# Edge sort of a graph network on one Trainium2 core: one-hot matmuls in bf16 with the fields in three parts, and the slots' bounds spread by TensorE

## The chip, the cores and the metric

The kernel runs on 1 core of one Trainium2 chip. The metric is device time in microseconds. Three runs of the kernel before gave 3521.5, 3522.25 and 3524.93 us, median 3522.25. TensorE's clock has two levels, 1.2 and 2.4 GHz; the profile shows which share of the full one was granted (0.865 on average).

## What is computed

Two graph layers, a feed-forward layer on selected rows and a mixture of experts run one after the other over 6250 nodes of width 256. The part that matters here is the list of 100,000 edges, which comes sorted by its target and must be grouped for both graph layers:

```python
def _L0_gnn_ref(x, A_indices, A_values, A_shape, W, bias, gamma, beta):
    h = jnp.einsum('nd,df->nf', x, W)
    row, col = (A_indices[0], A_indices[1])
    gathered = A_values[:, None] * h[col]
    agg = jax.ops.segment_sum(gathered, row, num_segments=A_shape)
...
edge_index = jnp.stack([src, dst])
x = x + _L0_gnn_ref(_layernorm(x, axis=-1), edge_index, edge_weight, 6250, ...)
x = x + _L0_ffn_ref(_layernorm(x, axis=-1)[None], ...)[0]
...
```

`row` is `src`, `col` is `dst`. So messages are summed by source node. The kernel sorts the edges by tiles of 128 source nodes (49 tiles) into a table of records in DRAM, once; both graph layers then walk that table.

## The kernel before

The first block of the program is the sort. The edges lie on 125 partitions with 800 columns (`EP`, `EJ`). They are taken in 40 groups (`NG`) of 20 columns (`GC`), so 2500 edges a group. For each group:

- `rank` (L633 to L639, TensorE) multiplies the tiles' one-hot table `hot` by `ranker`; `read_slots` (L528, VectorE) reduces the result from PSUM to a slot number for each edge.
- For each pair of groups VectorE splits the slot number into a row (0 to 127) and a column (0 to 23) and makes the columns' one-hots `to_column` (L543). For each group it multiplies them by the two fields of the edge, `code` (target and local node) and `w_e` (weight), into `value` (L548), and makes the rows' one-hots `to_row` in four pieces (L554).
- TensorE permutes with 20 fp32 matmuls (L661): `value` is stationary, 48 columns, `to_row` moves, 128 columns. The result, 48 x 128, is copied by ScalarE to `across` (L576), turned by TensorE (`turn`, L641) and copied by ScalarE to `rec` (L580), two deep. TensorE turns group g-1 behind the matmuls of group g.
- GpSimd scatters `rec` in three indirect DMAs to the table in DRAM (`scatter`, L360 to L370). A group's scatter waits until the one of the group before has landed; the copy to `rec` waits for the scatter of two groups before (L578).

Every fifth group VectorE also spreads the bounds of the next five groups' runs (`spread_edges`, L467) and, two groups later, works out their places (`place_runs`, L474). From group 9 on ScalarE normalises two tiles of x in each group (L589), and SP stores them (L332).

Behind the last group `order_slots` (L491) works out on VectorE, for the 832 slots, six values each: rank, tile, ring, lower bound, upper bound and first row. TensorE turns them (L670), ScalarE copies them (L592), SP stores all six to DRAM (L334), and then loads the three rows of bounds back, broadcast to all partitions (L338). VectorE compares them with the partition number into `in_slot` and `chunk_hot` (L523 to L526). The block ends when every scatter, store and load is done; then SP loads the sorted table (`rows`, L719) and the first graph layer starts.

All order is written out by hand: each engine has its own program, with semaphores between them. `s(...)` waits for an instruction's end before the next one of VectorE is issued.

Of the kernel before, what the change touches and what calls it, by code (L numbers as in the profile page):

```python
# [9 lines left out]
I32 = mybir.dt.int32  # L10
# [81 lines left out]
def build(nc, x, src, dst, edge_weight, g0_w, g0_bias, g0_gamma, g0_beta, f0_wr_in, f0_br, f0_w1, f0_b1_in, f0_w2, f0_b2_in,  # L92
# [5 lines left out]
    slot_map = dram("slot_map", (6 * SLOT_COLUMNS, P), I32)  # L98
    slot_rank_row, slot_tile_row, slot_ring_row, slot_lo_row, slot_hi_row, slot_row_row = (
        slot_map[f * SLOT_COLUMNS:(f + 1) * SLOT_COLUMNS, :].rearrange("k p -> (k p)")[0:SLOTS] for f in range(6))  # L100
# [6 lines left out]
    with ctx:  # L107
# [103 lines left out]
        with ExitStack() as scope, nc.Block() as block:  # L211
            here = lambda name, shape, dt=F32: sb(name, shape, dt, scope)
            early = -(-(nc.sbuf_base + 18 * 4 * D) // 32) * 32
            at_early = lambda name, shape, dt, before: nc.alloc_sbuf_tensor_at(name, shape, dt, offset=early + 4 * before)
            slot_bounds = at_early("slot_bounds", [P, 3, SLOTS], I32, 0)
# [4 lines left out]
            src_i = here("src_i", [P, EJ], I32)  # L220
            dst_i = here("dst_i", [P, EJ], I32)
            fields = here("fields", [P, 2, EJ])
            code, w_e = fields[:, 0, :], fields[:, 1, :]
            tile_b = here("tile_b", [P, EJ], BF16)
# [5 lines left out]
            ranker, ranker_f = here("ranker", [P, P], BF16), here("ranker_f", [P, P])  # L230
# [7 lines left out]
            base_hi, base_lo = (of[:].bitcast(BF16)[:, 0:EJ] for of in (src_i, dst_i))  # L238
# [10 lines left out]
            slot_rows = here("slot_rows", [6 * SLOT_COLUMNS, P], I32)  # L249
# [5 lines left out]
            over = here("over", [P, EJ])  # L255
            passed = over[:, 0:SLOT_COLUMNS * NT].rearrange("p (k t) -> p k t", t=NT)
# [4 lines left out]
            slot_i, row_i, high_i, column_i = (here(w, [P, 2, GC], I32) for w in ("slot_i", "row_i", "high_i", "column_i"))  # L261
# [3 lines left out]
            across = here("across", [2 * SLOT_C, 2, P])  # L265
            rec = here("rec", [P, 2, RUNS_D, RUN, 2])
# [4 lines left out]
            small_i = value[:].rearrange("p u j f c -> p (u j f c)").bitcast(I32)[:, 0:2 * P + NBLK * NG]  # L271
            zero = to_row[:].rearrange("p u j q -> p (u j q)")
# [15 lines left out]
            map_moved, map_in, bounds_in = sem("map_moved"), sem("map_in"), sem("slot_bounds_in")  # L288
# [5 lines left out]
            permuted, across_kept, turned, rec_kept = (sem(w) for w in ("permuted", "across_kept", "records_turned", "rec_kept"))  # L294
# [3 lines left out]
            ROW_PIECES, STATS_PER, XN_FROM, XN_PER = 4, 7, 9, 2  # L298
# [10 lines left out]
            def sums_of(u):  # L309
                return psum[0:2 * SLOT_C, 5 + u, 0:P]  # L310
# [6 lines left out]
            def _(sp):  # L317
# [16 lines left out]
                sp.dma_start(slot_map, slot_rows[:]).then_inc(map_moved, 16)  # L334
# [15 lines left out]
            def _(pool):  # L350
# [9 lines left out]
                def scatter(g):  # L360
                    if g % EG == 0:
                        pool.wait_ge(placed, g // EG + 1)
                    pool.wait_ge(rec_kept, g + 1)
                    if g >= 1:
                        pool.wait_ge(scattered[(g - 1) % 2], 16 * RUNS_D * ((g - 1) // 2 + 1))
                    pool.sem_inc(dma_open, 1)
                    for d in range(RUNS_D):
                        pool.indirect_dma_start(  # L368
                            by_row, bass.IndirectOffsetOnAxis(ap=place[:, g, d:d + 1].bitcast(U32), axis=0),
                            rec[:, g % 2, d, :, :].rearrange("p i f -> p (i f)"), None).then_inc(scattered[g % 2], 16)  # L370
# [5 lines left out]
            def _(dve):  # L376
# [45 lines left out]
                s(dve.scalar_tensor_tensor(code[0:EP, :], dst_i[0:EP, :], float(P), src_i[0:EP, :], ALU.mult, ALU.add))  # L422

# [32 lines left out]

                dve.wait_ge(hi_kept, 2)
# [33 lines left out]
                def order_slots():  # L491
# [30 lines left out]
                    dve.wait_ge(bounds_in, 48)  # L522
                    s(dve.tensor_scalar(in_slot[:], slot_bounds[:, 0, :], part[:, 0:1], None, ALU.is_le))  # L523
                    s(dve.scalar_tensor_tensor(in_slot[:], slot_bounds[:, 1, :], part[:, 0:1], in_slot[:], ALU.is_gt, ALU.mult))
                    s(dve.tensor_scalar(chunk_hot[:, 0, :], slot_bounds[:, 2, :], part[:, 0:1], None, ALU.is_equal))
                    s(dve.tensor_scalar(chunk_hot[:, 1, :], slot_bounds[:, 2, :], float(P), part[:, 0:1], ALU.add, ALU.is_equal))  # L526

                def read_slots(g):  # L528
# [3 lines left out]
                                      AX.XY, ALU.max).then_inc(slots_read, 1)  # L532

                for g in range(NG):
                    u = g % 2
                    if u == 0:
# [6 lines left out]
                        s(dve.tensor_tensor(to_column[0:EP].rearrange("p u j c -> p (u j) c"),  # L543
                                            column_i[0:EP].rearrange("p u j -> p (u j)").unsqueeze(2).to_broadcast([EP, 2 * GC, SLOT_C]),
                                            columns[0:EP, 0:SLOT_C].unsqueeze(1).to_broadcast([EP, 2 * GC, SLOT_C]), ALU.is_equal))
                    if g >= 2:
                        dve.wait_ge(permuted, g - 1)
                    dve.tensor_tensor(value[0:EP, u, :, :, :].rearrange("p j f c -> p f j c"),  # L548
                                      to_column[0:EP, u, :, :].unsqueeze(1).to_broadcast([EP, 2, GC, SLOT_C]),
                                      fields[0:EP, :, g * GC:(g + 1) * GC].unsqueeze(3).to_broadcast([EP, 2, GC, SLOT_C]), ALU.mult)  # L550
                    for q in range(ROW_PIECES):
                        of = slice(q * GC // ROW_PIECES, (q + 1) * GC // ROW_PIECES)
                        shape = [EP, GC // ROW_PIECES, P]
                        dve.tensor_tensor(to_row[0:EP, u, of, :], row_i[0:EP, u, of].unsqueeze(2).to_broadcast(shape),  # L554
                                          columns[0:EP, :].unsqueeze(1).to_broadcast(shape), ALU.is_equal).then_inc(to_row_ready, 1)
# [7 lines left out]
                    if g == NT // STATS_PER + 1:  # L563
                        dve.wait_ge(root_ready, 1)
                        s(dve.reciprocal(rstd[:], rstd[:]))
                        dve.scalar_tensor_tensor(minus_mean[:], moments[:, :, 0], -1.0, rstd[:], ALU.mult, ALU.mult).then_inc(scale_ready, 1)
                order_slots()

            @block.scalar
            def _(act):  # L570
                act.wait_ge(counts_made, BASES)
                act.copy(base_hi[0:TP, 0:4 * BLK], psum[0:TP, 4, 0:4 * BLK]).then_inc(hi_kept, 1)
                act.copy(base_hi[0:TP, 4 * BLK:EJ], psum[0:TP, 5, 0:EJ - 4 * BLK]).then_inc(hi_kept, 1)
                for g in range(NG):
                    act.wait_ge(permuted, g + 1)
                    act.copy(across[:, g % 2, :], sums_of(g % 2)).then_inc(across_kept, 1)  # L576
                    act.wait_ge(turned, g + 1)
                    if g >= 2:  # L578
                        act.wait_ge(scattered[g % 2], 16 * RUNS_D * (g // 2))
                    act.copy(rec[:, g % 2, :, :, :].rearrange("p d i f -> p f (d i)"),  # L580
                             psum[:, 4, 0:2 * SLOT_C].rearrange("p (f c) -> p f c", f=2)).then_inc(rec_kept, 1)
# [10 lines left out]
                act.copy(slot_rows[:], psum[0:6 * SLOT_COLUMNS, 7, 0:P]).then_inc(map_kept, 1)  # L592

            @block.tensor
            def _(pe):
# [45 lines left out]
                def turn(g):  # L641
# [1582 lines left out]
```

## Time and profile before

| | |
|---|---|
| median of 3 runs | 3522.25 us |
| the profiled execution's own time | 3520.38 us |
| its span | 3518.5 us |
| busy, of the span | TensorE 75%, VectorE 74%, GpSimd 63%, ScalarE 29% |
| the sort's loop on VectorE | 81.11 to 350.87 us |
| the sorted table's load is issued | 382.44 us |

The profile's times are us from the start of the span. DVE is VectorE, ACT ScalarE, POOL GpSimd, PE and PEld TensorE's matmuls and weight loads, SPq the DMA issues of SP. A timeline merges like neighbours (xcount): start, duration, engine, line, operation, and in brackets the idle time before and what ended it. A program's fp32 matmul shows as two entries. Idle time of an engine that is not the bottleneck costs nothing.

### The profile page before, as it was taken

The numbers are of one execution on the slowest core, as the hardware profiler recorded it, in microseconds if no ns is written. First come the engines' busy times: TensorE is split into PE (matmuls) and PEld (weight loads), VectorE is DVE, ScalarE is ACT, GpSimd is POOL, SyncE is SP. The second block draws the span as 40 slices with busy tenths as digits, with TensorE's granted clock in tenths as the row PEclk, the third lists the DMA queues.
The fourth block names the chain that finished last, engine by engine and source line by source line (L and its number), as shares of the span: only waits on it lengthen the run. The fifth ranks groups of instructions, "written<-read, shape, count | busy, mean of one in ns | idle before, by whom it ended". The sixth has DMA issues, their size and how long they took to land. (4 is left out here: it accounts for less than half of the span.)

```text
span 3518.5 us, 55756 instructions
## 1 busy us (share of the span) xinstructions
PE 2650.1 (75%) x15261; PEld 2240.8 (64%) x15261; DVE 2598.3 (74%) x6594; ACT 1030.8 (29%) x2122; POOL 2208.3 (63%) x2147
## 2 busy tenths in 40 slices
PE   6888466666666665889957777777777659999998
PEld 4677354454444444789945555555555459999997
DVE  6999566666666665966857777777777778888886
ACT  0011000000000002566501111111111168888886
POOL 0455577777777774345567777777777416666664
PEclk9999687878887886999978888887888779999999
DMA  3011333333333332000133333333333447776775
GB/s 98 10 43 33 115 106 106 105 105 105 105 105 105 105 105 78 1 1 25 43 109 110 112 112 111 112 111 111 113 111 112 127 136 219 214 219 212 219 213 141
DMA packets 164681, 389.02 MB, mean 111 GB/s; under 512 B 46379, under 2 KB 95604, under 8 KB 151021
## 3 DMA queue, kind: packets, MB, share of 16 engines
q0 software_dynamic: 99072, 233.49, 24.2%
q1 hardware_dynamic: 65389, 152.94, 12.9%
q8 instruction: 96, 1.57, 0.2%
q14 instruction: 124, 1.02, 0.1%
HBM read 343.97 MB, written 42.98 MB: 110 GB/s over the span
## 5 line engine op out<-in xcount | busy, mean ns | idle before, releaser
L1085 POOL DMA_INDIRECT g_got<-table,e_source x1568 | 1497.3, 955 | 503.7 <-issue 458.2
L1178 PE MATMUL psum<-g_got,g_route 128*128 x3328 | 1101.2, 490 | 634.5 <-DVE A L1111 278.3
L1178 PEld LDWEIGHTS psum<-g_got,g_route 128*128 128x128 f32 x3328 | 771.5, 243 | 884.6 <-issue 755.7
L1111 DVE TENSOR_TENSOR A<-A,psum 128x256 f32 x1664 | 698.7, 420 | 508.6 <-PE psum L1178 329.3
L1094 DVE TENSOR_SCALAR g_route<-columns,e_local,e_weight 128x128 f32<-128x128 f32 x1664 | 472.0, 363 | 17.2 <-issue 12.0
L368 POOL DMA_INDIRECT records<-rec,place x120 | 147.2, 1227 | 226.3 <-ACT rec L580 130.4
L1608 POOL TENSOR_TENSOR f_ht_lo<-f_ht,f_ht_hi 128x512 fp32r<-128x512 f32 x100 | 132.7, 1330 | 183.4 <-ACT f_ht_hi L1547 175.8
L142 PE MATMUL psum<-e_xt_hi,e_w_hi 128*128 128x256 f32 x832 | 238.1, 286 | 5.6 <-issue 5.4
L142 PE MATMUL psum<-e_w_hi,e_ht_hi 128*128 128x256 f32 x832 | 232.8, 280 | 3.1 <-DVE e_w_lo L2007 3.1
L143 PE MATMUL psum<-e_xt_lo,e_w_hi 128*128 128x256 f32 x832 | 233.7, 281 | 0.0
L144 PE MATMUL psum<-e_xt_hi,e_w_lo 128*128 128x256 f32 x832 | 233.7, 281 | 0.0
L143 PE MATMUL psum<-e_w_lo,e_ht_hi 128*128 128x256 f32 x832 | 232.6, 280 | 0.0
L144 PE MATMUL psum<-e_w_hi,e_ht_lo 128*128 128x256 f32 x832 | 232.4, 279 | 0.0
L1886 POOL DMA_INDIRECT out<-e_y,e_homes x104 | 177.3, 1704 | 63.4 <-POOL e_homes L1882 47.6
L661 PE MATMUL psum<-to_row,value 125*48 125x128 f32 x1600 | 191.6, 281 | 31.1 <-DVE to_row L554 31.1
L661 PEld LDWEIGHTS psum<-to_row,value 125*48 125x48 f32 x1600 | 180.9, 127 | 51.7 <-issue 27.4
L2152 ACT ACTIVATE e_ht<-psum,e_b 128x256 f32<-128x256 f32 x416 | 181.9, 473 | 97.3 <-PE psum L144 97.3
L830 ACT COPY A<-psum 128x256 f32 x52 | 19.4, 372 | 571.2 <-DVE node_stats L818 571.2
L2013 DVE TENSOR_TENSOR e_ht_lo<-e_ht,e_ht_hi 128x512 fp32r<-128x512 f32 x208 | 138.8, 689 | 49.8 <-ACT e_ht_hi L2156 48.5
L1999 DVE TENSOR_TENSOR e_w_lo<-e_w,e_w_hi 128x2048 fp32r<-128x2048 f32 x52 | 119.3, 2293 | 58.3 <-ACT e_w_hi L2161 58.3
L142 PEld LDWEIGHTS psum<-e_xt_hi,e_w_hi 128*128 128x128 f32 x832 | 157.5, 189 | 6.0 <-issue 6.0
L142 PEld LDWEIGHTS psum<-e_w_hi,e_ht_hi 128*128 128x128 f32 x832 | 158.6, 191 | 3.3 <-issue 3.3
(419 smaller groups left out, 5181.5 us busy)
## 6 DMA issues: line engine op xcount, KB each, us to landing
e_w<-in_m_w SPq DMA_DIRECT2D x104, 1024.0 KB, 5.1
g_got<-table,e_source POOLq DMA_INDIRECT x1568, 2.8
expert_table<-g_normal SPq DMA_DIRECT2D x52, 128.0 KB, 1.9
table<-xn SPq DMA_DIRECT2D x49, 128.0 KB, 1.7
X<-in_x SPq DMA_DIRECT2D x1, 6144.0 KB
table<-f_ring SPq DMA_DIRECT2D x24, 256.0 KB, 2.1
out<-X SPq DMA_DIRECT2D x1, 6144.0 KB
f_w<-in_f_w SPq DMA_DIRECT2D x2, 1024.0 KB, 6.9
```

What stands on the lines that cost most here:

```text
L142: pe.matmul(to, a_hi, b_hi, start=first, stop=False)
L143: pe.matmul(to, a_hi, b_lo, start=False, stop=False)
L144: return pe.matmul(to, a_lo, b_hi, start=False, stop=last)
L368: pool.indirect_dma_start(by_row, bass.IndirectOffsetOnAxis(ap=place[:, g, d:d + 1].bitcast(U32), axis=0), rec[:, g % 2, d, :, :].rearrang ...
L661: ins = pe.matmul(sums_of(u), value[0:EP, u, j, :, :].rearrange("p f c -> p (f c)"), to_row[0:EP, u, j, :], start=j == 0, stop=j == GC - 1)
L1085: pool.indirect_dma_start(got[:, c % RING, :], None, rows, bass.IndirectOffsetOnAxis(ap=source[:, c:c + 1].bitcast(U32), axis=0)).then_inc ...
L1094: ins = dve.tensor_scalar(route[:, (n * GB + j) % (GB + GSEM), :], columns[:], local[:, n * GB + j:n * GB + j + 1], weight[:, n * GB + j:n ...
L1111: dve.tensor_tensor(to, to, sums_of(c), ALU.add).then_inc(added, 1)
L1178: ins = pe.matmul(sums_of(c), route[:, c % (GB + GSEM), :], row(got, at[j % GSEM]), start=True, stop=True)
L1886: pool.indirect_dma_start(out, bass.IndirectOffsetOnAxis(ap=homes[:, u, j:j + 1].bitcast(U32), axis=0), y[:, u, j, :], None, bounds_check= ...
L2013: dve.tensor_tensor(ht_lo[:, u, of], ht[:, of], ht_hi[:, u, of], ALU.subtract).then_inc(h_split, 1)
L2152: act.activation(ht[:, b * MT:(b + 1) * MT], psum[:, 1 + b % 4, 0:MT], ACT.Gelu, bias=b1[:, one, b]).then_inc(hid_out, 1)
```

## The change

Four things. (1) The one-hots, the index operands and the values are bf16. The two fields, fp32, are split into three bf16 parts that add up to them exactly (`part_hi`, `part_mid`, `part_lo`); the split stands ahead of the loop. (2) The matmul's operands change places: `to_row` is stationary (128 columns), `value` moves (3 parts x 2 fields x 24 = 144 columns), so that the result lies as the scatter needs it. `keep_records`, one reduction on VectorE, adds the three parts into `rec`, now four deep; the copies on ScalarE and the turns on TensorE go. The inner dimension of all one-hots is now the edge in its group, so that TensorE reads `to_row` and `value` with a step of 20 elements. (3) The three rows of bounds are no longer stored and loaded: TensorE multiplies each column of bounds, broadcast to 128 columns, by the identity, and VectorE compares out of PSUM, in two halves. (4) `row_table` and `column_table` hold the numbers compared with, written out in bf16 by ScalarE.

```diff
+            ROW_PIECES, PARTS, RECS, STATS_PER, XN_FROM, XN_PER = 2, 3, 4, 7, 9, 2
...
+            part_hi, part_lo = here("part_hi", [P, 2, EJ], BF16), ends_i[:].bitcast(BF16)[:, :, EJ:2 * EJ]
+            parts = part_hi[:], part_mid[:], part_lo
...
-            to_row = here("to_row", [P, 2, GC, P])
-            to_column = here("to_column", [P, 2, GC, SLOT_C], BF16)
-            value = here("value", [P, 2, GC, 2, SLOT_C])
-            rec = here("rec", [P, 2, RUNS_D, RUN, 2])
+            row_table = here("row_table", [P, P, GC // ROW_PIECES], BF16)
+            column_table = here("column_table", [P, SLOT_C, GC], BF16)
+            to_row = here("to_row", [P, 2, P, GC], BF16)
+            to_column = here("to_column", [P, 2, SLOT_C, GC], BF16)
+            value = here("value", [P, 2, PARTS, 2, SLOT_C, GC], BF16)
+            rec = here("rec", [P, RECS, RUNS_D, RUN, 2])
...
+                return psum[:, 5 + u, 0:PARTS * 2 * SLOT_C]
...
                 sp.wait_ge(map_moved, 32)
-                for f, of in enumerate((slot_lo_row, slot_hi_row, slot_row_row)):
-                    sp.dma_start(slot_bounds[:, f, :], of.partition_broadcast(P)).then_inc(bounds_in, 16)
...
+                dve.wait_ge(parts_made, HIGH_PARTS)
+                dve.tensor_tensor(fields[0:EP], fields[0:EP], part_hi[0:EP], ALU.subtract).then_inc(fields_left, 1)
+                dve.wait_ge(parts_made, MIDDLE_PARTS)
+                dve.wait_ge(fields_left, 2)
+                s(dve.tensor_tensor(part_lo[0:EP], fields[0:EP], part_mid[0:EP], ALU.subtract))
                 dve.wait_ge(hi_kept, 2)
...
-                    dve.wait_ge(bounds_in, 48)
-                    s(dve.tensor_scalar(in_slot[:], slot_bounds[:, 0, :], part[:, 0:1], None, ALU.is_le))
...
+                    for h in range(2):
+                        of = slice(h * BANK, min(SLOTS, (h + 1) * BANK))
+                        lo, hi, first = (bounds_of(f, h) for f in range(3))
+                        dve.wait_ge(bounds_spread, h + 1)
+                        s(dve.tensor_scalar(in_slot[:, of], lo, part[:, 0:1], None, ALU.is_le))
...
+                def keep_records(g):
+                    dve.wait_ge(permuted, g + 1)
+                    if g >= RECS:
+                        dve.wait_ge(scattered[g % 2], 16 * RUNS_D * ((g - RECS) // 2 + 1))
+                    dve.tensor_reduce(rec[:, g % RECS, :, :, :].rearrange("p d i f -> p f (d i)"),
+                                      sums_of(g % 2).rearrange("p (k f c) -> p f c k", k=PARTS, f=2), AX.X, ALU.add).then_inc(rec_kept, 1)
...
+                        s(dve.tensor_copy(at_b[0:EP], at_i[0:EP]))
+                        for v in range(2):
+                            ins = dve.tensor_tensor(to_column[0:EP, v], column_b[0:EP, v, :].unsqueeze(1).to_broadcast([EP, SLOT_C, GC]),
+                                                    column_table[0:EP], ALU.is_equal)
+                        s(ins)
...
+                    for k in range(PARTS):
+                        dve.tensor_tensor(value[0:EP, u, k], to_column[0:EP, u].unsqueeze(1).to_broadcast(shape),
+                                          parts[k][0:EP, :, g * GC:(g + 1) * GC].unsqueeze(2).to_broadcast(shape), ALU.mult)
                     for q in range(ROW_PIECES):
                         of = slice(q * GC // ROW_PIECES, (q + 1) * GC // ROW_PIECES)
+                        dve.tensor_tensor(to_row[0:EP, u, :, of], row_b[0:EP, u, of].unsqueeze(1).to_broadcast([EP, P, GC // ROW_PIECES]),
+                                          row_table[0:EP], ALU.is_equal).then_inc(to_row_ready, 1)
+                    if g >= 1:
+                        keep_records(g - 1)
...
                 for g in range(NG):
                     act.wait_ge(permuted, g + 1)
-                    act.copy(across[:, g % 2, :], sums_of(g % 2)).then_inc(across_kept, 1)
-                    act.wait_ge(turned, g + 1)
-                    if g >= 2:
-                        act.wait_ge(scattered[g % 2], 16 * RUNS_D * (g // 2))
-                    act.copy(rec[:, g % 2, :, :, :].rearrange("p d i f -> p f (d i)"),
...
-                        ins = pe.matmul(sums_of(u), value[0:EP, u, j, :, :].rearrange("p f c -> p (f c)"), to_row[0:EP, u, j, :],
+                        ins = pe.matmul(sums_of(u), to_row[0:EP, u, :, j], value[0:EP, u, :, :, :, j].rearrange("p k f c -> p (k f c)"),
                                         start=j == 0, stop=j == GC - 1)
...
+                for h in range(2):
+                    for f in range(3):
+                        to = bounds_of(f, h)
+                        for k in range(4 * h, min(SLOT_COLUMNS, 4 * h + 4)):
+                            n = min(P, SLOTS - k * P)
+                            ins = pe.matmul(to[:, (k - 4 * h) * P:(k - 4 * h) * P + n], slot_columns[:, 3 + f, k:k + 1].to_broadcast([P, P]),
+                                            ident[:, 0:n], start=True, stop=True)
+                    ins.then_inc(bounds_spread, 1)
```

How the instructions stand on VectorE in a pair of groups, before (`row_i`, `high_i`, `column_i` are the parts of the slot number):

```order
L531 TENSOR_REDUCE slot_i<-psum 125x20 x2
L540 TENSOR_SCALAR row_i<-slot_i 125x40
L541 TENSOR_SCALAR high_i<-slot_i 125x40
L542 SCALAR_TENSOR_TENSOR column_i<-slot_i,high_i 125x40
L543 TENSOR_TENSOR to_column<-column_i,columns 125x960
L548 TENSOR_TENSOR value<-to_column,fields 125x2x20x24
L554 TENSOR_TENSOR to_row<-row_i,columns 125x640 x4
L548 TENSOR_TENSOR value<-to_column,fields 125x2x20x24
L554 TENSOR_TENSOR to_row<-row_i,columns 125x640 x4
```

and in the changed kernel (`at_i` holds row and column, `at_b` is its bf16 copy, `ends_i` holds the third part, `rec` the records of the group before):

```order
L551 TENSOR_REDUCE slot_i<-psum 125x20 x2
L567 TENSOR_SCALAR at_i<-slot_i 125x40
L568 TENSOR_SCALAR high_i<-slot_i 125x40
L569 SCALAR_TENSOR_TENSOR at_i<-slot_i,high_i 125x40
L570 CAST at_b<-at_i 125x80
L572 TENSOR_TENSOR to_column<-at_b,column_table 125x480 x2
L579 TENSOR_TENSOR value<-to_column,part_hi 125x960
L579 TENSOR_TENSOR value<-to_column,part_mid 125x960
L579 TENSOR_TENSOR value<-to_column,ends_i 125x960
L583 TENSOR_TENSOR to_row<-at_b,row_table 125x128x10 x2
L558 TENSOR_REDUCE rec<-psum 128x2x24
```

The group's second half repeats the last five rows. The records' reduction now stands on VectorE behind the next group's row one-hots; before, their copies stood on ScalarE.

The queue of SP at the end of the block, before:

```order
L334 DMA slot_map<-slot_rows 42x128
L335 DMA tile_of_rank_row<-rank_tile_i 1x50
L338 DMA slot_bounds<-slot_map 128x832 x3
L340 DMA step_rank<-slot_map 1x52x1
L342 DMA slot_tile<-slot_map 1x832
```

and in the changed kernel:

```order
L347 DMA slot_map<-row_table 21x128
L348 DMA tile_of_rank_row<-rank_tile_i 1x50
L351 DMA step_rank<-slot_map 1x52x1
L353 DMA slot_tile<-slot_map 1x832
```

The store shrinks to the three values that the later loads need, and the three broadcast loads are gone from this queue.

## Rows read from the trace of the kernel before

**Rows 1.** Busy time by stretch: time, PE, PEld, DVE, ACT, POOL, clock, DMA, GB/s.

```profile
200.00:240.00 40.00, 34.86 (x264) 28.13 (x263) 39.48 (x54) 8.02 (x24) 23.60 (x17) 1.00 0.14 44
```

**Rows 2.** VectorE's timeline, last pair: start, us, engine, line, operation, [idle <-releaser].

```profile
338.77 2.30 DVE L531 TENSOR_REDUCE slot_i<-psum 125x20 int32<-125x1000 f32 x2
...
341.65 1.16 DVE L543 TENSOR_TENSOR to_column<-column_i,columns 125x960 bf16<-125x960 int32 x1
342.84 1.16 DVE L548 TENSOR_TENSOR value<-to_column,fields 125x960 f32<-125x960 bf16 x1
343.92 3.02 DVE L554 TENSOR_TENSOR to_row<-row_i,columns 125x640 f32<-125x640 int32 x4
346.86 1.15 DVE L548 TENSOR_TENSOR value<-to_column,fields 125x960 f32<-125x960 bf16 x1
...
350.87 0.18 DVE L493 CAST end_i<-end_of_rank 128x49 int32<-128x49 f32 x1
...
359.56 0.17 DVE L520 SCALAR_TENSOR_TENSOR slot_columns<-slot_columns,chunk_of_slot 128x7 f32<-128x7 f32 x1
```

**Rows 3.** Timeline of all engines, 60 to 100 us.

```profile
71.32 1.05 DVE L461 TENSOR_TENSOR dst_i<-psum,src_i 50x480 bf16<-50x480 f32 x2 [9.21 <-ACT src_i L573]
...
81.11 2.44 DVE L531 TENSOR_REDUCE slot_i<-psum 125x20 int32<-125x1000 f32 x2 [2.08 <-PE psum L637]
...
99.26 0.20 ACT L580 COPY rec<-psum 128x48 f32<-128x48 f32 x1 [5.46 <-PE psum L645]
```

**Rows 4.** GpSimd's timeline, scatters 0, 16, 38 and 39.

```profile
100.47 1.19 POOL L368 DMA_INDIRECT records<-rec,place  x1 [93.75 <-ACT rec L580]
...
210.08 1.71 POOL L368 DMA_INDIRECT records<-rec,place  x1 [1.92 <-DMA records<-rec,place]
...
366.20 0.97 POOL L368 DMA_INDIRECT records<-rec,place  x1 [1.92 <-issue]
...
375.92 1.70 POOL L368 DMA_INDIRECT records<-rec,place  x1 [6.20 <-issue]
```

**Rows 5.** Timeline of all engines, 355 to 470 us.

```profile
365.59 0.26 ACT L592 CAST slot_rows<-psum 42x128 int32<-42x128 f32 x1
...
367.33 1.29 SPq L338 DMA_DIRECT2D slot_bounds<-slot_map  x3
...
382.44 3.19 SPq L719 DMA_DIRECT2D rows<-records  x7
```

**Rows 6.** VectorE's groups by form, whole execution: count | busy, mean ns | idle.

```profile
L413 DVE TENSOR_SCALAR hot<-tile_b 125x800 bf16<-125x800 bf16 x49 | 13.7, 362 | 0.0
...
L2070 DVE COPY r_sums<-psum 128x392 f32<-128x392 f32 x2 | 1.1, 568 | 0.0
...
L421 DVE TENSOR_SCALAR src_i<-src_i 125x800 int32<-125x800 int32 x1 | 0.6, 576 | 0.0
```

**Rows 7.** TensorE's groups by form, whole execution.

```profile
L661 PE MATMUL psum<-to_row,value 125*48 125x128 f32 x1600 | 191.6, 281 | 31.1 <-DVE to_row L554 31.1
...
L637 PE MATMUL psum<-hot,ranker 127*128 127x500 bf16 x80 | 39.0, 634 | 7.0 <-DVE slot_i L531 3.4 <-DMA hot<-dst_i 3.3
...
L739 PE MATMUL psum<-chunk_hot,rows 128*128 128x128 f32 x24 | 5.9, 358 | 0.0
```

**Rows 8.** TensorE's timeline, 2840 to 2853 us, a bf16 burst of a later stage.

```profile
2848.32 1.51 PE L1988 MATMUL psum<-e_fields,r_is_lo 128*128 128x112 bf16 x14
```

**Rows 9.** Timeline of all engines, 224 to 237 us.

```profile
227.09 0.66 DVE L470 TENSOR_TENSOR spread<-edges,ident 40x500 f32<-40x500 f32 x1
227.58 5.03 POOL L368 DMA_INDIRECT records<-rec,place  x1 [0.30 <-issue]
...
228.75 3.01 DVE L554 TENSOR_TENSOR to_row<-row_i,columns 125x640 f32<-125x640 int32 x4
...
231.69 2.29 DVE L531 TENSOR_REDUCE slot_i<-psum 125x20 int32<-125x1000 f32 x2
```

**Rows 10.** Groups of the page, GpSimd: count | busy, mean ns | idle before.

```profile
L368 POOL DMA_INDIRECT records<-rec,place x120 | 147.2, 1227 | 226.3 <-ACT rec L580 130.4
```

More of the change, by code:

```diff
@@ L97, in build @@
     kept_fields = [dram("edge_source", (P, CHUNKS), I32), dram("edge_local", (P, SLOTS)), dram("edge_weights", (P, SLOTS))]
-    slot_map = dram("slot_map", (6 * SLOT_COLUMNS, P), I32)
-    slot_rank_row, slot_tile_row, slot_ring_row, slot_lo_row, slot_hi_row, slot_row_row = (
-        slot_map[f * SLOT_COLUMNS:(f + 1) * SLOT_COLUMNS, :].rearrange("k p -> (k p)")[0:SLOTS] for f in range(6))
+    slot_map = dram("slot_map", (3 * SLOT_COLUMNS, P), I32)
+    slot_rank_row, slot_tile_row, slot_ring_row = (
+        slot_map[f * SLOT_COLUMNS:(f + 1) * SLOT_COLUMNS, :].rearrange("k p -> (k p)")[0:SLOTS] for f in range(3))
     tile_of_rank_row = dram("tile_of_rank_row", (TP,), I32)
@@ L229, in build @@
             earlier = here("earlier", [P, BLK])
-            ranker, ranker_f = here("ranker", [P, P], BF16), here("ranker_f", [P, P])
+            ranker = here("ranker", [P, P], BF16)
             ones_b = here("ones_b", [P, 1], BF16)
@@ L255, in build @@
             over = here("over", [P, EJ])
+            ranker_f = over[:, 0:P]
             passed = over[:, 0:SLOT_COLUMNS * NT].rearrange("p (k t) -> p k t", t=NT)
@@ L270, in build @@
             minus_mean = here("minus_mean", [P, NT])
[L271 to L272 removed]
+            small_i = value[:].rearrange("p u k f c j -> p (u k f c j)").bitcast(I32)[:, 0:2 * P + NBLK * NG]
+            zero = to_row[:].rearrange("p u r j -> p (u r j)").bitcast(F32)
             words = 2 * RECORDS // P
@@ L293, in build @@
             to_row_ready = sem("to_row_ready")
-            permuted, across_kept, turned, rec_kept = (sem(w) for w in ("permuted", "across_kept", "records_turned", "rec_kept"))
+            permuted, rec_kept = sem("permuted"), sem("rec_kept")
+            fields_left, parts_made = sem("fields_left"), sem("parts_made")
             scattered = [sem("scattered0"), sem("scattered1")]
@@ L570, in _ @@
             def _(act):
+                act.wait_ge(consts_done, 1)
+                act.copy(row_table[:], columns[:].unsqueeze(2).to_broadcast([P, P, GC // ROW_PIECES])).then_inc(parts_made, 1)
+                act.copy(column_table[:], columns[:, 0:SLOT_C].unsqueeze(2).to_broadcast([P, SLOT_C, GC])).then_inc(parts_made, 1)
+                act.wait_ge(fields_left, 1)
+                act.copy(part_hi[0:EP], fields[0:EP]).then_inc(parts_made, 1)
+                act.wait_ge(fields_left, 2)
+                act.copy(part_mid[0:EP], fields[0:EP]).then_inc(parts_made, 1)
                 act.wait_ge(counts_made, BASES)
@@ L591, in _ @@
                 act.wait_ge(map_turned, 1)
-                act.copy(slot_rows[:], psum[0:6 * SLOT_COLUMNS, 7, 0:P]).then_inc(map_kept, 1)
+                act.copy(slot_rows, psum[0:3 * SLOT_COLUMNS, 7, 0:P]).then_inc(map_kept, 1)
             @block.tensor
```

61 lines of the change are left out of this document (25 added, 36 removed).

## Prediction

> **What bounds the kernel now.** The change touches one stage only, the sort at the start of the program, so I read that stretch. First the busy times by stretches: between 200 and 240 us VectorE is busy for 39.48 of 40 us [rows 1], the other engines have air. So VectorE sets the pace inside the loop over the 40 groups. Its timeline gives the price of a pair of groups: the last runs from 338.77 to 350.87, 12.10 us, made of slot reading and small integer work 2.88, the columns' one-hots 1.19, then twice the values (1.08) and four pieces of row one-hots (2.94) [rows 2]. The loop as a whole runs from 81.11 [rows 3] to 350.87, 269.8 us.
>
> But VectorE does not end the stage. GpSimd's timeline shows what does: the scatters run one group after the other, each waiting until the one before has landed. The first starts at 100.47, the last of 40 at 375.92 [rows 4], 25 us after VectorE is through with the groups; the mean interval is 275.45 / 39 = 7.06 us. The queue of SP then loads the sorted rows at 382.44 [rows 5]: there the stage ends, and all later work hangs on it. Two things near the end belong to the change. ScalarE converts the slots' rows only at 365.59 [rows 5], though VectorE had them ready at 359.73 [rows 2]. And the three loads of the bounds go out at 367.33 [rows 5], after which the last scatter starts 9.72 us behind the one before it, having waited 6.20 where others wait 1.92 [rows 4].
>
> So there are two chains, VectorE's loop with the ordering of the slots behind it, and the scatters. The stage ends with the later one.
>
> **Part by part.** *Values and one-hots.* Two-source VectorE operations on 4-byte data cost, start to start, 0.735 us for 640 elements (2.94 / 4) and 1.08 for 960 [rows 2], which is 0.045 us plus 1.08 ns an element. The change makes every operand of these operations bf16 but gives them more elements: values 3 x 960 instead of 960, rows 2 x 1280 instead of 4 x 640, columns 2 x 480 instead of 960. No row shows a two-source operation with all operands in 2 bytes. Its bounds are the 1.08 ns of the 4-byte rows and the one-source bf16 operation, 13.7 us for 49 times 800 elements, 0.35 ns an element [rows 6]. Between the two I go by what the width is worth to one source: 800 elements take 576 ns in 4 bytes and 362 in 2 bytes, 279 start to start [rows 6], a factor of 1.6 to 2.1. I take half, 0.54 ns. Then a value operation is 0.56 us, a row operation 0.74, the columns' pair 0.31 + 0.42 = 0.73 (its end is waited for, which costs 0.11 more, as 1.19 against 1.08 shows).
>
> The Trainium skill (VectorE: DVE Perf Modes, "The perf-mode tier table") lets a two-source bf16 operation reach two elements a cycle and no more, 1224 ns for 2048 elements against 2293 in fp32. By its slope, some 0.52 ns, the pair below would be about 10.5 us, an estimate; no run here shows it yet.
>
> *VectorE's new work.* A cast of 80 indices a pair: 0.2 us, at most the 0.58 of 800 elements [rows 6]. The reduction of three partial sums out of PSUM, 144 elements a group: a copy that reads PSUM with a stride takes 568 ns for 392 elements [rows 6], so between 0.21 (in proportion) and 0.57; I take 0.3. A pair is then 2.88 + 0.2 + 0.73 + 6 x 0.56 + 4 x 0.74 + 2 x 0.3 = 10.73 us, 1.37 less than now, 27.4 us over 20 pairs. The loop ends near 350.9 - 27.4 = 323.5.
>
> *Splitting the fields.* Two subtractions of 1600 elements (1.8 us each by the 4-byte price) with ScalarE's copy between them stand ahead of the base subtraction, where VectorE idles for 9.21 us until ScalarE's copies [rows 3]. Some 5.5 us of work fits into that and costs nothing; without the cover it would be those 5.5. ScalarE's tables are made in the same idle stretch.
>
> *TensorE.* The permutation now keeps it busy for 191.6 us, 4.79 a group; the ranking takes 39.0, 0.98 a group, and stays [rows 7]. It becomes one bf16 pass of 20 matmuls with 144 columns. A bf16 burst of 14 matmuls with 112 columns takes 1.51 us in its slower form [rows 8]; by columns a group is 20 x 144 / 1568 x 1.51 = 2.8 us. With ranking 3.8, so TensorE stays behind VectorE's 6.06 (242.4 / 40, all else in the loop counted).
>
> *Start of the scatters.* The first record is now kept after the second group's row one-hots: 81.11 + 2.88 + 0.2 + 0.73 + 3.16 (three values, two rows), 0.66 for the spread [rows 9], 3.16 + 0.3, makes 92.2. The scatter stands 1.2 behind, as 100.47 behind ScalarE's copy at 99.26 [rows 3]: 93.4 instead of 100.47, since two copies and a turn are gone from this way.
>
> *Pace of the scatters.* Three issues at a mean of 1.227 us [rows 10], two gaps of 0.30 [rows 9] and about 2 us until the last has landed [rows 4] make 6.3 us a group, against VectorE's 6.06. So the scatters become the slower chain by a little. The change adds a wait: VectorE's reduction waits for the scatter of four groups before, with the whole next group queued behind it. At 0.24 us a group the scatters fall back 9.4 us in all, less than four groups, so this wait costs nothing; it would from some 0.6 a group on. Last scatter: 93.4 + 39 x 6.3 = 339.1; with the 6.5 from there to the row loads (382.44 - 375.92), 345.6.
>
> *Ordering the slots.* It starts when the last group is kept: 323.5, 1.4 for the second half of TensorE's group, 0.3, and takes 8.86 (350.87 to 359.73): 334.1. Then TensorE turns the map and spreads the bounds with 21 fp32 matmuls of two passes, 0.246 us a pass (5.9 / 24) [rows 7]: 0.6 + 12 x 0.49 = 6.5 for the first half, 10.9 for the second. VectorE's comparisons out of PSUM take 0.69 for 512 columns and 0.49 for 320 (from the strided copy), four for each half; done 12.9 after, at 347.0. Now the comparisons end 18 us after the map is ready. The map's own store and loads run beside them, ScalarE being free at once.
>
> *Sum.* The chains end at 345.6 and 347.0, both with several us of play, and the stage ends with the later one: I take 350 instead of 382.4. Nothing behind it is changed, so the gain is 32.4 us, and the profiled execution's 3520.38 becomes 3488. The median of the runs lies 1.9 above that execution, within what runs differ by, and I stay with 3488.
>
> **Rivals.** *Scatters held off by VectorE.* With VectorE idle an issue takes 0.97 us (366.20) [rows 4]; the mean is 1.227, and once it took 5.03: it started at 227.58, while two-source operations stood behind each other on VectorE, and ended 0.9 us after the first reduction out of PSUM began at 231.69 [rows 9]. The change puts five such operations in a row in each group. For this rival: there are more of them. Against: the chain is shorter, 3.2 us against 4.0, and ends in a reduction out of PSUM each time. Price: the stage ends at 93.4 + 39 f + 6.5. At an interval f of 6.9 that is 369; from f = 7.24, 0.94 a group more, all gain is gone; at 8 it is 412, 3550 us.
>
> The Trainium skill (SBUF — State Buffer, "Who interferes with whom") says that a VectorE instruction with two SBUF inputs and a GpSimd instruction that reads SBUF keep each other out for a whole instruction. By that rule, the trace agrees: the 5.03 us are such a stretch.
>
> *The width is worth nothing to two sources.* At 1.08 ns an element a value operation stays 1.08 and a row operation is 1.43; the pair is 2.88 + 0.2 + 1.3 + 6.48 + 5.72 + 0.6 = 17.2, 102 us more over 20 pairs. The loop ends at 453, the ordering at 476, 3614 us. For: no row shows the faster form. Against: one source gains.
>
> *TensorE becomes the bound.* It now reads both operands with a step of 40 bytes, which no row shows. VectorE's 6.06 less ranking leaves 5.08 a group: 254 ns a matmul decide, against 139 by the slow burst. At 350 ns a group takes 8 us, the loop 319, the stage ends near 424, 3562 us.
>
> *The end is fixed by something else*, as by the stores of normalised rows: then nothing changes. They are paced by the same groups, so this is unlikely.
>
> **Chances.** My forecast 0.67; longer intervals of the scatters that leave over 7 us of gain 0.15; so long that they leave less or none 0.07; no worth in the width 0.05; TensorE 0.04; nothing 0.02. A measurement here tells 0.2%, 7 us. Faster 0.82, same 0.05 (0.03 and 0.02), slower 0.13. The range goes from both chains 13 us earlier (intervals under 6, the reduction at its lower bound, TensorE quick), 3475, to intervals of 7.0, 93.4 + 273 + 6.5 = 373, with 2 us of play 3513; above lies 0.18, below 0.02.
>
> **What would show it.** Right: value operations near 0.56 us and row operations near 0.74 start to start, the first scatter near 93, intervals near 6.3, VectorE's loop over by 326, no wait of 15 us before the comparisons, the rows loaded near 350. Wrong: value operations near 1.1 us; issues of 2 us and more in most groups; VectorE waiting for matmuls before the reduction, or for scatters from the middle of the loop on; comparisons that end long after the last scatter has landed.

## The result, and the profile after

The changed kernel takes 3540.81 us (median of 8 runs, 3535.92 to 3544.06), against 3522.57 of the kernel before in the same session: a ratio of 1.0052 with a 95% interval of 1.0041 to 1.0063. It is slower by 18 us, where the prediction had it 32 us faster. The execution profiled after took 3535.57 us, 15.2 more than the one before.

The stretch that [rows 1] show reads like this after the change (columns as there):

```profile
200.00:240.00 40.00, 38.73 (x119) 17.70 (x117) 31.61 (x57) 5.47 (x10) 20.65 (x15) 0.59 0.12 36
```

VectorE and TensorE have changed places: VectorE fell from 39.48 to 31.61 us of 40, TensorE rose from 34.86 to 38.73, and its granted clock fell from 1.00 to 0.59. TensorE's timeline in the same stretch shows a pair of groups:

```profile
200.75 2.03 PE L663 MATMUL psum<-spread,ones 40*128 40x500 f32 x2
202.71 3.52 PE L670 MATMUL psum<-hot,ranker 127*128 127x500 bf16 x4
205.94 10.66 PE L688 MATMUL psum<-value,to_row 125*128 125x144 bf16 x40
216.42 3.52 PE L670 MATMUL psum<-hot,ranker 127*128 127x500 bf16 x4
```

From one ranking to the next 13.71 us pass; over the loop, from the ranking at 100.05 to the one at 348.81, a pair takes 14.63 on average, as TensorE also spreads the edges' bounds (L663, 14.2 us in all between 80 and 375 us) and waits for VectorE. The 40 permutation matmuls take 205.94 to 216.42, 262 ns each. The four ranking matmuls take 3.23, 0.81 each; their 39.0 us in 80 [rows 7] became 67.3 (whole execution). From one to the next of them, a median of 418 ns passed before and of 832 now. VectorE's timeline beside it shows what it does with its time:

```profile
202.07 1.55 DVE L583 TENSOR_TENSOR to_row<-at_b,row_table 125x1280 bf16<-125x1280 bf16 x2
203.54 0.29 DVE L558 TENSOR_REDUCE rec<-psum 128x48 f32<-128x144 f32 x1
...
204.89 0.65 DVE L579 TENSOR_TENSOR value<-to_column,ends_i 125x960 bf16<-125x960 bf16 x1
205.46 1.55 DVE L583 TENSOR_TENSOR to_row<-at_b,row_table 125x1280 bf16<-125x1280 bf16 x2
211.43 0.31 DVE L558 TENSOR_REDUCE rec<-psum 128x48 f32<-128x144 f32 x1 [4.43 <-PE psum L688]
```

A value operation takes 0.57 us start to start, two row operations 1.47 (202.07 to 203.54): what the prediction had. Then VectorE waits 4.43 us for TensorE, in the reduction that keeps a group's records. The groups of matmuls and of VectorE between 80 and 375 us say the same of the whole loop (count | busy, mean ns | idle before, releaser):

```profile
L688 PE MATMUL psum<-value,to_row 125*128 125x144 bf16 x800 | 213.5, 441 | 8.9 <-DVE to_row L583 8.9
```

```profile
L558 DVE TENSOR_REDUCE rec<-psum 128x48 f32<-128x144 f32 x40 | 12.2, 304 | 50.8 <-PE psum L688 50.8
```

The mean of 441 ns is longer than the 262 from start to start because matmuls overlap. The end of the stage, in the timeline of all engines:

```profile
374.95 0.31 DVE L558 TENSOR_REDUCE rec<-psum 128x48 f32<-128x144 f32 x1 [4.89 <-PE psum L688]
...
379.78 0.96 POOL L379 DMA_INDIRECT records<-rec,place  x1 [2.65 <-issue]
...
384.37 0.41 PE L694 MATMUL psum<-ident,slot_columns 128*21 128x128 f32 x1 [9.46 <-DVE slot_columns L537]
...
384.57 6.46 PE L700 MATMUL psum<-ident,slot_columns 128*128 128x128 f32 x42
...
394.02 0.55 DVE L546 TENSOR_SCALAR chunk_hot<-psum,part 128x320 f32<-128x320 f32 x1
395.09 1.30 SPq L751 DMA_DIRECT2D rows<-records  x3
```

Before, VectorE was through with its groups at 350.87 [rows 2], 25 us ahead of the last scatter [rows 4], and the ordering of the slots was hidden in that lead. Now VectorE is tied to TensorE up to 374.95, and ordering, turning, spreading and comparing follow one after the other for 20 us. They end at 394.6, while the last scatter's first issue went out at 379.78. The rows are loaded at 395.09 in place of 382.44 [rows 5], 12.65 us later; the other 2.5 us of the difference lie in the rest of the program, which is not changed.

### The profile page after: what moved, and what is told of

The parts are those of the page before. It is cut to its first block and busy times, and to the rows that moved or that the text cites. A ratio compares the mean times of both kernels' runs of the same rounds, so it can differ in the third digit from the quotient of the medians.

```text
span 3533.7 us, 54160 instructions
## 1 busy us (share of the span) xinstructions
PE 2674.2 (76%) x14463; PEld 2167.0 (61%) x14463; DVE 2571.9 (73%) x6680; ACT 1024.0 (29%) x2046; POOL 2208.2 (62%) x2147
## 3 DMA queue, kind: packets, MB, share of 16 engines
q8 instruction: 90, 1.47, 0.2%
## 5 line engine op out<-in xcount | busy, mean ns | idle before, releaser
L1210 PE MATMUL psum<-g_got,g_route 128*128 x3328 | 1078.6, 482 | 659.5 <-DVE A L1143 298.5
L1210 PEld LDWEIGHTS psum<-g_got,g_route 128*128 128x128 f32 x3328 | 757.6, 238 | 905.9 <-issue 782.3
L688 PE MATMUL psum<-value,to_row 125*128 125x144 bf16 x800 | 213.5, 441 | 8.9 <-DVE to_row L583 8.9
L688 PEld LDWEIGHTS psum<-value,to_row 125*128 125x128 bf16 x800 | 119.6, 151 | 122.0 <-issue 33.7
```

Of the source, the lines that this page charges most:

```text
L688: ins = pe.matmul(sums_of(u), to_row[0:EP, u, :, j], value[0:EP, u, :, :, :, j].rearrange("p k f c -> p (k f c)"), start=j == 0, stop=j == ...
L1210: ins = pe.matmul(sums_of(c), route[:, c % (GB + GSEM), :], row(got, at[j % GSEM]), start=True, stop=True)
```

## The experiments

The theory: the 262 ns come from the step of 20 elements (40 bytes) with which TensorE now reads its operands. Rivals: the lower granted clock and the 272 columns of a load and a matmul, whatever their step; or a price of each instruction.

**Bursts of matmuls by themselves.** 18 bursts of 20 matmuls go behind the last permutation, each on its own line with its own pair of steps. Two of them:

```diff
+                for j in range(20): pe.matmul(probe_to, flat_row[:, 0:2541:20], flat_value[:, 0:144:1], start=True, stop=True)
...
+                for j in range(20): pe.matmul(probe_to, flat_row[:, 0:128:1], flat_value[:, 0:2861:20], start=True, stop=True)
```

> The kernel after the change with 18 bursts of 20 matmuls (bf16, 128 columns loaded, 144 columns moved, into a PSUM bank that is not in use) put behind TensorE's last permutation; each burst is one line and has its own pair of steps, from 1 to 20 elements, for the two operands. The bursts add their own time and nothing else. Theory 'step': the 262 ns of a permutation matmul come from reading with a step of 20 elements (40 bytes). Then both operands at step 1 take 130 ns or less a matmul, both at step 20 about 262 again, and the bursts with one operand at step 20 tell which operand it is; with smaller steps the time falls back to that of step 1. Theory 'clock': the time comes from the lower granted clock and from 272 columns in a row whatever their step: then every burst that runs at the lower level takes 220 to 262 ns, at step 1 too.

TensorE's timeline (start, us; the steps of loaded and moved operand by line: L696 1 and 1, L697 20 and 20, L698 1 and 20, L699 20 and 1, L705 20 and 1, L706 1 and 2, L707 1 and 4, L708 1 and 8, L709 1 and 10):

```profile
375.19 2.58 PE L696 MATMUL psum<-value,to_row 125*128 125x144 bf16 x20 [0.40 <-DVE rec L558]
377.56 5.38 PE L697 MATMUL psum<-value,to_row 125*128 125x144 bf16 x20
382.76 5.32 PE L698 MATMUL psum<-value,to_row 125*128 125x144 bf16 x20
387.90 2.58 PE L699 MATMUL psum<-value,to_row 125*128 125x144 bf16 x20
...
397.03 1.46 PE L705 MATMUL psum<-value,to_row 125*128 125x144 bf16 x20
398.32 1.45 PE L706 MATMUL psum<-value,to_row 125*128 125x144 bf16 x20
399.61 2.76 PE L707 MATMUL psum<-value,to_row 125*128 125x144 bf16 x20
402.19 5.29 PE L708 MATMUL psum<-value,to_row 125*128 125x144 bf16 x20
407.30 5.38 PE L709 MATMUL psum<-value,to_row 125*128 125x144 bf16 x20
```

The granted clock of some of these stretches (time, PE busy, clock, DMA share, GB/s):

```profile
375.19:377.56 2.37, 2.37 (x21) 0.50 0.03 7
377.56:382.76 5.20, 5.20 (x23) 0.50 0.05 8
...
397.03:398.32 1.29, 1.29 (x23) 1.00 0.00 0
398.32:399.61 1.29, 1.29 (x24) 1.00 0.00 0
399.61:402.19 2.58, 2.58 (x24) 1.00 0.00 0
402.19:404.70 2.51, 2.51 (x12) 1.00 0.00 0
404.70:407.30 2.60, 2.60 (x12) 0.54 0.00 0
...
407.30:412.50 5.20, 5.20 (x22) 0.50 0.00 0
```

Start to start over 20, the burst of the change's steps (L697) takes 260 ns a matmul, so the price is there without VectorE's work. It is all on the moved operand: step 20 on the loaded one alone costs as much as no step, 118 ns at clock 0.50 (L699 and L696) and 64 at 1.00 (L705). The moved operand costs 64 ns at step 2, 129 at step 4, 256 at step 8, 260 at step 10 and 257 at step 20 (L698). And the step decides, not the clock: a later burst with both at step 4 (L712) took 131 ns at a mean clock of 0.62, and in the burst with step 8 both halves, one at 1.00 and one at 0.54, hold 12 matmuls (those that began before a half count in it too). The clock theory falls: bursts without a step at 0.50 take 118 ns, not 262. The clock fell within the burst with step 8; what brought it down, these bursts do not show.

The Trainium skill (SBUF — State Buffer, "Door 1: The DMA port swizzle") has accesses in 16-byte lines, at full bandwidth from two hits to a line on. By that rule step 4, two values to a line, would be free; the trace agrees for step 2 and for the flat price from step 8 on (one value to a line), but step 4 costs double at the full clock, and here the measurement decides.

**The step on the real path.** In step2 the same operands lie in runs of 2 over j, so TensorE reads at a step of 2; VectorE writes as many elements in as many operations. Its core:

```diff
+            ROW_RUN, VALUE_RUN, ROW_CUT = 2, 2, 5
...
-            to_row = here("to_row", [P, 2, P, GC], BF16)
-            value = here("value", [P, 2, PARTS, 2, SLOT_C, GC], BF16)
+            to_row = here("to_row", [P, 2, GC // ROW_RUN, P, ROW_RUN], BF16)
+            value = here("value", [P, 2, PARTS, GC // VALUE_RUN, 2, SLOT_C, VALUE_RUN], BF16)
...
-                        ins = pe.matmul(sums_of(u), to_row[0:EP, u, :, j], value[0:EP, u, :, :, :, j].rearrange("p k f c -> p (k f c)"),
+                        ins = pe.matmul(sums_of(u).rearrange("p (k m) -> p k m", k=PARTS), to_row[0:EP, u, j // ROW_RUN, :, j % ROW_RUN], value[0:EP, u, :, j // VALUE_RUN, :, :, j % VALUE_RUN].rearrange("p k f c -> p k (f c)"),
```

The tables, the parts of the fields and VectorE's operands are laid out to match. The others change the runs alone: step4 has 4 and 4, step10 has 10 and 10, step2value has 10 for the rows and 2 for the values; step2row lays out only the rows anew, with runs of 2.

> The kernel after the change with both operands of the permutation laid out so that TensorE reads them with a step of 2 elements (4 bytes) in place of 20; VectorE's operations keep their number and size, with inner runs of 2 elements in place of 10 and 20. Theory 'step': a matmul falls from 262 to 140 ns or less, TensorE is no longer busy all the time, and the pace goes to VectorE (some 11.5 to 12.2 us a pair in place of 13.7) or to the scatters: the stage ends 25 to 40 us earlier than after the change, 3500 to 3515 us in all, faster than before the change too. Should runs of 2 cost VectorE its double rate, a value operation goes to 1.08 us and a row operation to 1.4, the pair to 17 us and the time to about 3605, with a quick matmul all the same. Theory 'clock': a matmul stays at 250 to 262 ns and the time at 3536 to 3544. Theory 'scatters' (TensorE is only busy because it waits inside its bursts): the matmul gets shorter and the time stays.

> As the kernel with both operands at step 2, but only the loaded operand (the one-hots of the rows) is laid out anew; the moved one (the values) keeps its step of 20 elements. Theory 'step, loaded operand': a matmul falls as far as with both, to 140 ns or less. Theory 'step, moved operand': it stays at 250 to 262 ns. Both alike in it: between, at 180 to 220 ns.

> As step2, but the loaded operand (the rows' one-hots) keeps a wide step, 10 elements (20 bytes); only the moved operand (the values) is read at step 2. The bursts put the whole price on the moved operand: then a permutation matmul takes as little as in step2 (TensorE's bursts 1.3 to 2.4 us a group, at either clock level) and the time is that of step2, 3503 to 3515 us. If the loaded operand costs something beside other engines' work, which the bursts had not, a matmul takes 140 ns or more and TensorE's idle time shrinks.

> As step2, but both operands at a step of 4 elements (8 bytes). By the bursts a matmul takes 131 ns at either clock level, twice step 2 at the full clock. A group on TensorE is then 2.6 us plus two rankings of up to 0.80 each, 4.2 us, still behind VectorE's 5.7: the time is that of step2, 3503 to 3515 us, though the matmuls take twice as long. If the pace follows TensorE whatever its share, the time lies between step2 and the change, near 3522.

> As step2, but both operands at a step of 10 elements (20 bytes), half the change's step. The bursts had 256 to 260 ns a matmul from a step of 8 elements on, at the full and at the half clock. So a matmul stays at 255 to 262 ns, TensorE is busy all the time again, and the time is that of the change, 3536 to 3544 us. If the price went with the distance between columns, it would be 130 to 190 ns and the time near 3510.

Measured: step2 3508.74 us, ratio 0.9957 [0.9942, 0.9972]; step2value 3517.53, 0.9983 [0.9973, 0.9994], 2.5 us above its range; step4 3514.93, 0.9975 [0.9963, 0.9986]; step2row 3538.94 and step10 3545.86 (one run each; the kernel before stood at 3519.93 and 3530.93 beside them). The permutation's group between 80 and 375 us, of step2row, step10, step4 and step2value in this order:

```profile
L691 PE MATMUL psum<-value,to_row 125*128 125x144 bf16 x800 | 210.7, 438 | 8.9 <-DVE to_row L586 8.9
```

```profile
L693 PE MATMUL psum<-value,to_row 125*128 125x144 bf16 x784 | 213.2, 446 | 8.1 <-DVE to_row L588 8.1
```

```profile
L693 PE MATMUL psum<-value,to_row 125*128 125x144 bf16 x800 | 112.0, 311 | 61.5 <-DVE to_row L588 61.5
```

```profile
L693 PE MATMUL psum<-value,to_row 125*128 125x144 bf16 x800 | 88.9, 290 | 79.5 <-DVE to_row L588 79.5
```

With the rows alone at step 2 TensorE's time does not change, with the values alone it falls as far as in step2 (88.6), and half the change's step helps nothing: the bursts' prices hold on the path. Of step2, VectorE's groups, TensorE's timeline and the busy times of the stretch that [rows 1] show:

```profile
L588 DVE TENSOR_TENSOR to_row<-at_b,row_table 125x1280 bf16<-125x1280 bf16 x80 | 62.0, 816 | 0.0
...
L583 DVE TENSOR_TENSOR value<-to_column,part_hi 125x960 bf16<-125x960 bf16 x40 | 26.2, 655 | 0.7
```

```profile
203.97 2.56 PE L693 MATMUL psum<-value,to_row 125*128 125x144 bf16 x20 [1.92 <-DVE to_row L588]
206.32 3.29 PE L675 MATMUL psum<-hot,ranker 127*128 127x500 bf16 x4
211.42 1.47 PE L693 MATMUL psum<-value,to_row 125*128 125x144 bf16 x20 [1.81 <-DVE to_row L588]
```

```profile
200.00:240.00 40.00, 24.66 (x157) 15.64 (x158) 39.38 (x73) 7.64 (x14) 24.28 (x17) 0.70 0.14 43
```

VectorE's operations cost what they cost with runs of 20 and 10 (816 ns for a row operation after the change too, 654 for a value), and now it is TensorE that waits. A group of 20 matmuls takes 2.56 or 1.47 us as the clock goes. The clock stays low here too, 0.70 where the kernel before had 1.00, and the four ranking matmuls take 3.29 us, about as long as after the change: the slower ranking does not hang on the wide step.

**Fewer columns at the old step.** This kernel leaves the third part of the fields out of the computation; the sources come out rounded, and later stages work on other rows.

```diff
-            ROW_PIECES, PARTS, RECS, STATS_PER, XN_FROM, XN_PER = 2, 3, 4, 7, 9, 2
+            ROW_PIECES, PARTS, RECS, STATS_PER, XN_FROM, XN_PER = 2, 2, 4, 7, 9, 2
```

> The kernel after the change with two parts of the fields in place of three; the third, smallest part is left out of the computation. The step stays at 20 elements, but 96 columns are moved in place of 144. Theory 'step, per moved column': a matmul falls by a third, to 175 ns, a group to 3.5 + 1.6 = 5.1 us, TensorE has idle time again, VectorE's shorter pair (three operations fewer of 0.57 us in two groups, some 10.3 us) and the scatters decide, and the time is 3500 to 3515 us. Theory 'fixed price of a strided matmul' (its load, its issue): a matmul stays at 262 ns and the time near 3538.

TensorE's timeline:

```profile
208.87 3.71 PE L688 MATMUL psum<-value,to_row 125*128 125x96 bf16 x20
212.40 3.51 PE L670 MATMUL psum<-hot,ranker 127*128 127x500 bf16 x4
```

20 matmuls from 208.87 to 212.40 are 177 ns each, two thirds of 262 for two thirds of the columns: the price is per moved column, 1.8 ns. The sort ends with the rows' load at 351.35, 43.7 us before that of the change. The whole takes 3526.11 (one run), not 3500 to 3515: with other node values the experts' stage has 108 row tiles in place of 104, so only the sort can be compared.

**The two parts of the change apart.** bounds_only is the kernel before with item (3) of the change alone, the bounds spread by TensorE, here called the second part; sort_only is the change without it, with the three loads back.

```diff
-                for f, of in enumerate((slot_lo_row, slot_hi_row, slot_row_row)):
-                    sp.dma_start(slot_bounds[:, f, :], of.partition_broadcast(P)).then_inc(bounds_in, 16)
...
+                pe.wait_ge(rec_kept, NG)
+                for h in range(2):
+                    for f in range(3):
+                        to = bounds_of(f, h)
...
```

> The kernel before the change with only the second part of the change: the slots' bounds are spread over the partitions by TensorE, without the three loads behind the stored map; the sort stays in fp32. The comparisons are done some 10 us after the map is ready, near 370 us in place of 378, ScalarE still behind the scatters with the map's conversion. If the three loads had held up the last scatter (it waited 6.20 us for its issue where others wait 1.92), it starts some 4 us earlier, and the sorted rows are loaded near 378 in place of 382.4: 3517 to 3520 us, a ratio of 0.9985 to 0.9990. If the last scatter's late start has another cause, the time does not change: 3522 to 3523.

> The kernel after the change with its second part undone: the bounds go through the stored map and three loads again, the sort stays as the change has it. TensorE's pace is untouched: 40 groups at 6.8 us, comparisons done only after the loads, some 4 to 10 us later than after the change. If the two parts add up (the bounds alone were worth 0.0011 of the time, 4 us, and 7 us in the profile), this kernel stands at 3545 to 3549 us, a ratio of 1.006 to 1.008 to the kernel before. If the bounds' part costs time behind TensorE's late end, it is faster than the change: under 3538.

bounds_only takes 3516.23 us, ratio 0.9989 [0.9980, 0.9998]. Its GpSimd and SP at the end:

```profile
369.03 0.96 POOL L369 DMA_INDIRECT records<-rec,place  x1 [2.72 <-issue]
...
374.33 3.48 SPq L732 DMA_DIRECT2D rows<-records  x7
```

The last scatter waits 2.72 us in place of 6.20 [rows 4], as expected if the loads had held it up; the rest of the 8.1 us in this profile are scatters that ran a little closer. But sort_only takes 3539.59, 1.0044 [1.0027, 1.0061], and not the 3545 to 3549 of two parts that add up. There the loads go out behind the last scatter; from the map to the end of the comparisons 11.7 us pass, and 10.25 with TensorE's spreading. So behind TensorE's late end the second part is worth 1.5 us, which these runs cannot tell; the loss comes from the rest of the change, the sort in bf16.

**What ends the sort when TensorE does not.** step2 was run again, and beside it with eight buffers of records (RECS = 8 for 4).

> The kernel step2 once more, in five rounds beside the next one, to place it against the kernel before: 3505 to 3515 us, a ratio of 0.995 to 0.998. The scatters end its sort (mean interval 6.78 us, the rows loaded at 363 us where the kernel before has 382), so the exact time hangs on their interval: 0.1 us in it is 4 us.

> As step2, with eight record buffers in place of four, so that VectorE's reduction waits for the scatter of eight groups before. In step2 these waits sum to 13.9 us, 5.2 the longest, all near the end of the loop. If the scatters end the stage, VectorE gets through its loop and the slots' order some 14 us earlier, the waits are gone, and the time is that of step2 within 4 us. If VectorE's waits end the stage, it gets 5 us or more shorter.

step2 has 3518.87 us, 0.9968 [0.9959, 0.9976], its median 3.9 above the range, where the kernel before stood at 3530.93 here, 11 us above the earlier session. With eight buffers it is 3521.57 us, 0.9978 [0.9969, 0.9987], within the 4 us. The timeline of that kernel's end:

```profile
344.87 0.55 DVE L549 TENSOR_SCALAR chunk_hot<-psum,part 128x320 f32<-128x320 f32 x1
...
348.39 0.97 POOL L382 DMA_INDIRECT records<-rec,place  x1 [1.90 <-issue]
...
355.17 0.96 POOL L382 DMA_INDIRECT records<-rec,place  x1 [3.27 <-issue]
...
358.77 0.98 POOL L382 DMA_INDIRECT records<-rec,place  x1 [1.36 <-DMA records<-rec,place]
361.67 0.97 POOL L382 DMA_INDIRECT records<-rec,place  x1 [1.92 <-issue]
...
369.03 0.97 POOL L382 DMA_INDIRECT records<-rec,place  x1 [3.85 <-issue]
...
374.55 1.29 SPq L756 DMA_DIRECT2D rows<-records  x3
```

VectorE has finished the comparisons at 345.4, and the scatters go on alone to 371.57 at intervals of 6.8, 6.5 and 7.4 us. The scatters end this sort. With nothing on VectorE each issue takes its 0.97, and yet these three intervals are hardly shorter, 6.9 on average against 7.07 over the whole run: what varies is the wait until records have landed, 1.92 to 3.85 us ahead of a group and once 1.36 inside one. Three intervals of one profile do not settle how much VectorE adds to the others: the one before them (342.98 to 348.39, VectorE idle for the second half) is 5.41, and parts2, whose VectorE has fewer operations, has 6.51 on average with issues of 1.07. So step2 beats both kernels, by 11 to 15 us of the one before (0.9957 and 0.9968), and by no more than the scatters allow.

## Why the prediction was wrong

**Right.** Two-source bf16 operations: 0.57 us a value and 0.735 a row operation, for 0.56 and 0.74. The columns' pair 0.77 for 0.73, the cast 0.24 for 0.2, the reduction 0.30 for 0.3, a choice between 0.21 and 0.57. In recs8, where VectorE's reduction waits 1.8 us in all for TensorE and not at all for the scatters, its loop ends at 325.4, for 323.5. The fields' splitting lay in VectorE's idle stretch: 4.12 us of idle were left. The loop began at 80.56 (81.11), the first scatter at 94.29 (93.4). By the Trainium skill (VectorE: DVE Perf Modes, "The perf-mode tier table") two elements a cycle are the best that such an operation can do; the trace agrees, with 0.57 us for 960.

**The step that failed: "TensorE".** It sized a group of 20 matmuls at 2.8 us, 139 ns each, by the columns of a burst that reads without a step [rows 8]. They take 5.24. The text named the step of 40 bytes, "which no row shows", and still took the price of the nearest dense row as if the step cost nothing; the other end had not been bounded. The rival "TensorE becomes the bound" is what happened, at its own decision point: 254 ns were to decide, 262 came. By its sum, with 0.98 us of ranking, that would have been a group of 6.2, hardly later than VectorE's 6.06. It is 6.85 in the pair shown, because the ranking went from 0.98 to 1.6 us a group as the clock fell, and 7.3 on average, with the spreading of the edges' bounds (0.36 a group) and some waiting: costs that neither the forecast nor the rival had. Over 40 groups the slower ranking is some 25 us, an estimate, and more than the loss; step2 pays it too and is faster, as its TensorE has time to spare. The rival's chance of 0.04 was far too low for a price that no row bounded.

**A second term was too small, hidden behind the first: the pace of the scatters.** 6.3 us a group were forecast. step2 and its kin, where the scatters decide, have 6.78 to 7.07 (last less first start, by 39), hardly less than the 7.06 of before. The sum took "about 2 us" until the last record has landed; that is the least (1.90), and by its own mean interval the kernel before has 7.06 - 3 x 1.227 - 0.6 = 2.8. With 7.0 the stage would have ended at 373, a gain of 9.5 us, and 3511, just inside the range; step2 has 11 to 15. The rival that had VectorE holding off GpSimd's issues gave such a time, but not for its reason: the issues did not get longer, 1.15 to 1.19 us on average in these kernels against 1.227 before. How much of the interval VectorE makes stays open.

**The wait for the scatter of four groups before** was to cost nothing. After the change it did cost nothing, as VectorE's reduction waits for TensorE alone there (50.8 us). In step2 it holds VectorE for 13.9 us near the end of the loop, and by recs8 these cost nothing either: without them the time is the same.

**The bounds.** Spreading them was forecast to end 12.9 us after the map; it took 10.25. What they were to bring, the last scatter's 6.20 us of wait, was right for the kernel before (bounds_only) and is worth nothing where TensorE's end comes later than the scatters'.

## What to carry to other kernels

A layout that gives one engine unit steps hands its step to the engine that reads the result: price both sides, and ask for the moved operand of a matmul first. Between a layout that suits VectorE and one that suits TensorE there are short runs: runs of 2 elements kept VectorE's speed and took the whole price off TensorE. An operation without a row for its access pattern has no price from its size alone; a rival whose decision point lies below twice the assumed price wants more than a chance of 0.04.

## What the hardware showed

In the bursts, a matmul's loaded operand could be read at every step tried (1, 2, 4, 8, 10 and 20 elements, 2 to 40 bytes) at next to no cost. Its moved operand cost 0.45 ns a column at steps 1 and 2, 0.9 at step 4 and 1.8 at steps 8, 10 and 20 (at a clock of 1.00 for the first two, at 1.00 and 0.50 for the third). While matmuls with wide steps kept TensorE busy 37 to 40 us of 40, the granted clock was 0.50 to 0.66, and the ranking matmuls between them took 832 ns in place of 418 (medians, start to start). That the wide steps brought the clock down is not shown: in step2, without them and with TensorE busy for 24.66 of 40 us, it was 0.70 and the ranking as slow, where the kernel before had 1.00 with 34.86.
